# Writing out the projection and attention loops, spreading the keys' angle tables, and reordering loads and gathers in a four-layer conditioned block

## The chip, the cores and the metric

The kernel is one program on one core of one Trainium2 chip. Its metric is the device time of one execution in microseconds (us). A core has five engines that run their own instruction streams and meet at semaphores: TensorE (PE, whose weight loads the profile shows apart as PEld), VectorE (DVE), ScalarE (ACT), GpSimd (POOL) and SyncE (SP). SP starts most transfers here; POOL starts the gathers, which pick rows of a table by indices that lie on the chip.

## The reference

Four layers with residual sums work on x of shape 32 x 32 x 512 (32 sequences of 32 tokens), in float32.

```python
# layer 0: attention with a paged cache; 32 query heads, 8 key heads, head size 128
q, k, v = x@Wq.T, x@Wk.T, x@Wv.T           # 4096, 1024, 1024 columns
q, k = rope(rmsnorm(q, wq), pos), rope(rmsnorm(k, wk), pos)
kc, vc = k_cache[block_table], v_cache[block_table]      # 16 pages of 32 rows for each sequence
scores = q·concat(kc, k) * SCALE, masked beyond cache_seqlens
x = x + (softmax(scores)·concat(vc, v)) @ Wo.T
# layer 1: gated MLP (1376 wide); each sequence adds its own rank-16 terms
hid = silu(x@Wg.T + lora_gate) * (x@Wu.T + lora_up)
x = x + hid@Wd.T + lora_down
# layer 2: rank-16 residual by sequence; layer 3: dense 512x512 plus a rank-32 term by sequence
x = x + 16/16 * lora(x, A2, B2);  x = x + x@W3.T + 0.5 * lora(x, A3, B3)
```

## The kernel before

Products in float32 are made as three products: each operand is split into a rounded part (suffix _hi, written by ACT or POOL) and the rest (_lo, a subtraction on DVE or POOL), and PE adds lo·hi, hi·hi and hi·lo in PSUM (`product3`, lines 121 to 123). No scheduler orders the work: every engine's stream is written out by hand in blocks, each with one function for each engine, and a block ends with a barrier of all engines.

**Projection** (`project_qkv`). Twelve tiles of 512 output columns (8 of queries, 2 of keys, 2 of values), each for 8 tiles of 128 tokens. A pair of query or key tiles is 16 steps. In a step PE makes twelve 512-wide products and, three steps later, four transposes (L382). ACT squares (L451), scales (L461), and copies the transposes out (L472); DVE multiplies by the cosine and sine tables (L563, L567) and makes the mean square (L573 to L579); POOL adds the two halves (L622). Pair 0 is written out, pairs 1 to 3 are a loop (`Fori`), and pair 4 (the keys) is written out again. Between pairs 0 and 1 DVE runs `later()`: the four halves of the keys' cosine and sine tables (`tables(1, 1.0)`, L545, L547) and seven small index computations.

**Attention** (`attend`). 32 sequences x 8 key heads = 256 units, 16 to a pass of two sequences. Pass 0 is written out, passes 1 to 14 are a `Fori` loop on each engine, pass 15 is written out. In a unit PE makes six score products (L121 to L123), five transposes of the probabilities (L835, L838) and five products with values (L850, L851). POOL splits one query tile for each unit (L785 q_hi, L787 q_lo), four units ahead of PE, and, between those, once for each sequence copies four row numbers and issues four gathers of key pages (L205, L210) and four of value rows (L218, L223). SP issues the other key pages, the query tiles, the new values and the stores of the outputs. In the last pass SP then issues the first two tiles of output weights (L655) and the first half of two output tiles (L662).

**Output projection** (`project_out`). Eight steps k, with buffers 0 and 1 in turn; DVE counts its splits in `lo_done`, eight for each k. POOL gathers the A tables of layer 1 here.

**Tail** (`tail`). Layers 1 to 3 for two halves of the tokens. Half 0 is written out, half 1 is the body of a loop. For each of 11 blocks f of the MLP, PE makes the gate and up products (`gate`), then adds the low-rank terms from the gathered B rows (`gate_rank`, L1392), ACT applies silu (L1548), DVE multiplies (L1635). `gate(f)` uses weight buffer f % 2 and PSUM banks that the multiplication of block f - 2 must have left. The four gathers of B rows (b_gu0 to b_gu3) stand first on POOL in the tail (L1185), and `gate_rank` waits for all four. The split of block 2's weights stands on ACT behind the silu of block 0 (L1518) and on DVE behind its multiplication (L1603).

## Time and profile before

| what | us |
|---|---|
| median of 3 runs | 1468.07 (1467.19 to 1468.63) |
| profiled execution, its own time | 1469.24 |
| its span, first to last instruction | 1467.4 |
| PE busy / DVE busy / ACT busy / POOL busy | 1410.2 / 1029.0 / 911.0 / 833.8 |

The span is what the trace shows; the execution's own time is 1.84 us longer, which lies around the span. The attention takes the stretch from about 326 to 990 us, the projection what is before it, the output projection 990 to 1174, the tail the rest. An engine's idle time is shown with what ended it; "issue" stands where no releaser is seen in the records. Gathers are issued by POOL as DMA_INDIRECT, and their issue counts as POOL's busy time.

### The profile page before, as it was taken

Reading aid. Unit: us, or ns where it says so; the run is one execution under the profiler, and the core shown is the slowest. Engines: PE = TensorE matmul, PEld = TensorE weight load, DVE = VectorE, ACT = ScalarE, POOL = GpSimd, SP = SyncE. Lnnn points to the kernel's source line nnn. Section 1 sums busy time; section 2 is a strip of 40 time slices with the busy share of each in tenths; the row PEclk is TensorE's granted clock in tenths of the full one; section 3 lists DMA queues with packets and bytes.
Section 4 is the critical chain, followed back from the end, with each engine's and each line's share of the span. In section 5 each row is a group of like instructions: output and inputs, shape, how many; then the busy total and the mean of one; then the engine's idle time right before and its main releaser. Section 6 shows DMA issues by size and latency. Waiting matters only on the chain. (4 is left out here: it accounts for less than half of the span.)

```text
span 1467.4 us, 32046 instructions
## 1 busy us (share of the span) xinstructions
PE 1410.2 (96%) x9304; PEld 1255.5 (86%) x9304; DVE 1029.0 (70%) x2344; ACT 911.0 (62%) x2166; POOL 833.8 (57%) x1127
## 2 busy tenths in 40 slices
PE   5999999999999999999999999989999989999999
PEld 3878888878999999999999999987888867877787
DVE  8989999708999999989999998966233223344324
ACT  5878888737888888878888887865224033232321
POOL 6646566547787787777878777727100055463500
PEclk8999999999999999999999999999999999999999
DMA  5222325287898889888888987948440053264311
GB/s 170 87 87 115 143 86 199 79 304 238 278 298 280 270 267 288 289 267 270 271 286 286 297 276 243 285 182 326 187 161 12 0 201 116 70 196 133 116 51 58
DMA packets 194528, 284.96 MB, mean 194 GB/s; under 512 B 17441, under 2 KB 153377, under 8 KB 188962
## 3 DMA queue, kind: packets, MB, share of 16 engines
q1 hardware_dynamic: 163490, 184.27, 38.4%
q0 software_dynamic: 30976, 99.90, 20.2%
q8 instruction: 34, 0.56, 0.2%
q14 instruction: 28, 0.23, 0.1%
HBM read 240.06 MB, written 44.04 MB: 194 GB/s over the span
## 5 line engine op out<-in xcount | busy, mean ns | idle before, releaser
L850 PE MATMUL ps<-probs_t,v_pages 128*128 128x128 f32 x2048 | 273.3, 277 | 4.8 <-DMA v_pages<-in_v_rows,v_rows_now 2.9
L901 ACT ACTIVATE probs<-probs,low 128x544 f32<-128x544 f32 x256 | 192.1, 750 | 112.2 <-DVE low L945 110.0
L850 PEld LDWEIGHTS ps<-probs_t,v_pages 128*128 128x128 f32 x2048 | 251.3, 193 | 8.8 <-DMA v_pages<-in_v_rows,v_rows_now 3.1
L938 DVE TENSOR_TENSOR k_lo<-k_pages,k_hi 128x576 fp32r<-128x576 f32 x256 | 198.5, 776 | 43.9 <-ACT k_hi L878 43.9
L121 PE MATMUL ps<-k_hi,q_lo 128*128 128x272 f32 x512 | 172.1, 336 | 16.2 <-DVE k_lo L938 7.8
L945 DVE CUSTOM_DVE_ANT_0 probs<-ps,mask 128x544 f32<-128x544 f32 x256 | 182.9, 714 | 0.0
L932 DVE TENSOR_SCALAR probs<-probs,inv 128x544 f32<-128x544 f32 x256 | 149.2, 583 | 38.4 <-PE ps L123 4.8
L878 ACT ACTIVATE k_hi<-k_pages 128x576 fp32r<-128x576 f32 x256 | 170.6, 667 | 4.8 <-DMA k_pages<-in_k_pages 3.9
L121 PE MATMUL ps<-w_qkv_hi,x_lo 128*128 128x512 f32 x384 | 160.3, 417 | 9.7 <-POOL w_qkv_lo L606 8.3
L223 POOL DMA_INDIRECT v_pages<-in_v_rows,v_rows_now x128 | 130.4, 1018 | 58.5 <-issue 31.6
L210 POOL DMA_INDIRECT k_pages<-in_k_pages,k_rows_now x128 | 130.4, 1019 | 55.2 <-issue 29.3
L622 POOL TENSOR_TENSOR turned<-m 128x512 f32<-128x512 f32 x80 | 103.1, 1289 | 102.9 <-ACT normed L461 67.1
L886 ACT ACTIVATE probs_t<-ps 128x512 f32<-128x512 f32 x256 | 147.9, 578 | 17.2 <-PE ps L838 17.2
L835 PE MATMUL ps<-consts,probs 128*128 128x128 f32 x1024 | 155.6, 275 | 0.0
L123 PE MATMUL ps<-w_qkv_lo,x_hi 128*128 128x512 f32 x384 | 152.4, 397 | 0.0
L122 PE MATMUL ps<-w_qkv_hi,x_hi 128*128 128x512 f32 x384 | 151.6, 395 | 0.0
L123 PE MATMUL ps<-k_lo,q_hi 128*128 128x272 f32 x512 | 150.6, 294 | 0.0
L122 PE MATMUL ps<-k_hi,q_hi 128*128 128x272 f32 x512 | 150.2, 293 | 0.0
L787 POOL TENSOR_TENSOR q_lo<-q,q_hi 128x128 fp32r<-128x128 f32 x256 | 136.5, 533 | 20.5
L785 POOL CAST q_hi<-q 128x128 fp32r<-128x128 f32 x256 | 112.6, 440 | 26.7 <-POOLq L302 11.6
L835 PEld LDWEIGHTS ps<-consts,probs 128*128 128x128 f32 x1024 | 124.0, 142 | 0.3 <-DVE probs L932 0.2
L121 PEld LDWEIGHTS ps<-k_hi,q_lo 128*128 128x128 f32 x512 | 98.6, 193 | 22.1 <-issue 13.5
(158 smaller groups left out, 3260.6 us busy)
## 6 DMA issues: line engine op xcount, KB each, us to landing
k_pages<-in_k_pages SPq DMA_DIRECT2D x384, 128.0 KB
q_scratch<-k_pages SPq DMA_DIRECT2D x8, 2048.0 KB, 7.3
q<-q_scratch SPq DMA_DIRECT2D x32, 512.0 KB
o_scratch<-o_t SPq DMA_DIRECT2D x32, 512.0 KB
o_in<-o_scratch SPq DMA_DIRECT2D x16, 1024.0 KB, 8.8
w_qkv<-in_w_qkv SPq DMA_DIRECT2D x11, 1024.0 KB, 8.9
w_gu<-in_w_gu SPq DMA_DIRECT2D x22, 512.0 KB, 4.1
k_pages<-k_scratch SPq DMA_DIRECT2D x64, 128.0 KB
```

What stands on the lines that cost most here:

```text
L121: nc.tensor.matmul(dst, ll, rh, start=start, stop=False)
L122: nc.tensor.matmul(dst, lh, rh, start=False, stop=False)
L123: return nc.tensor.matmul(dst, lh, rl, start=False, stop=stop)
L787: nc.gpsimd.tensor_tensor(q_lo[slot][:, :], q[n][:, h, :], q_hi[slot][:, :], ALU.subtract)\
L835: nc.tensor.transpose(ps[:, (4 + b) * BANK + c * P:(4 + b) * BANK + c * P + P], src[:, CHUNK[c]:CHUNK[c] + P], ident)
L850: nc.tensor.matmul(dst, vg[n][:, c, h * D:h * D + D], pt[b][:, c, :], start=(c == 0), stop=False)
L878: nc.scalar.activation(k_hi[j % RING][:, :, :], kg[n][:, :, h, :], ACT.Copy).then_inc(k_hi_done, 1)
L886: nc.scalar.activation(pt[b][:, :, :].rearrange("p c x -> p (c x)"), bank(ps, 4 + b), ACT.Copy)
L901: nc.scalar.activation(p[:, :], p[:, :], ACT.Exp, bias=low[b][:, 0:1], scale=-1.0, accum_out=tot[b][:, :]).then_inc(exp_done, 1)
L932: nc.vector.tensor_scalar(p[:, :], p[:, :], inv[j % 2][:, 0:1], None, ALU.mult).then_inc(prob_done, 1)
L938: nc.vector.tensor_tensor(k_lo[j % RING][:, :, :], kg[n][:, :, h, :], k_hi[j % RING][:, :, :], ALU.subtract)\
L945: nc.vector.tensor_tensor_reduce(out=pr[j % PROBS][:, :].rearrange("p (g x) -> p g x", g=2), in0=score_banks(j), in1=mask[j // HK][:, :].r ...
```

## The change

The loops of the projection and of the attention are written out on every engine, so that counts and addresses are constants where they were registers. DVE makes the four halves of the keys' tables one at a time behind steps 6, 9, 12 and 15 of pair 1, and the index computations after the last pair; POOL's first gather of values waits for those. SP issues the first output weights only when the last sequence's values have arrived. Buffers 0 of the output weights and outputs live on to the end, and b_gu0 to b_gu2, both b_dn and one a2 tile are views into them; POOL gathers b_gu0 to b_gu2 in the output projection, as soon as the splits of k = 6 have read these buffers. In half 0 of the tail, ACT and DVE split block 2's weights ahead of block 0's silu.

```diff
-        def pairs(eng, body, later=lambda: None):
-            body(0, True, 0)
-            later()
-            with eng.Fori(1, PAIRS_Q) as it:
-                body(it, False, 0)
-            body(PAIRS_Q, False, 1)
+        def pairs(eng, body):
+            for it in range(PAIRS):
+                body(it, it == 0, it // PAIRS_Q)
...
+                KEY_TABLES = {6: 0, 9: 1, 12: 2, 15: 3}
...
+                        if it == 1 and j in KEY_TABLES:
+                            last = table_part(1, 1.0, KEY_TABLES[j])
+                            if KEY_TABLES[j] == 3:
+                                then(last)
...
-                pairs(dve, body, later)
+                pairs(dve, body)
+                rows()
...
-                pool.wait_ge(mul_done, QK_STEPS)
+                pool.wait_ge(rows_done, 1)
                 gather_values(nc, pool, a, t, kv, kv["v0"], 0, 0)
...
         def pairs(eng, body, last=False):
-            body(0, True, False)
-            with eng.Fori(1, PAIRS - last) as it:
-                body(it, False, False)
-            if last:
-                body(PAIRS - 1, False, True)
+            for it in range(PAIRS):
+                body(it, it == 0, last and it == PAIRS - 1)
...
                     if last:
+                        sp.wait_ge(v_in[1], PAIRS * 16 * KCH)
                         for n in range(2):
                             load_out_w(sp, a, wo, n, n)
...
                 gather_table(nc, pool, a, tf, "a_down")
+                pool.wait_ge(lo_done, (HK - 1) * PER_K)
+                for g in range(3):
+                    gather(nc, pool, a, tf, tf["b_gu"][g], "b_gu", I_NOW_G + g, tf["b_gu_in"])
...
+    from_o = wo["o"][0][:, :, :, :].rearrange("p b r s -> p (b r s)")
+    from_w = wo["w"][0][:, :, :].rearrange("p r e -> p (r e)")
...
+        "b_gu": [from_o[:, 0:FPAD], from_o[:, FPAD:2 * FPAD], from_w[:, 0:FPAD]],
+        "b_dn": [from_o[:, 2 * FPAD + g * HID:2 * FPAD + g * HID + HID] for g in range(2)],
+        "a2_0": from_w[:, FPAD:FPAD + HID],
...
-                    for g in range(GPH2):
+                    for g in range(3 if first else 0, GPH2):
                         gather(nc, pool, a, tf, b_gu[g][:, :], "b_gu", I_NOW_G + g, b_gu_in)
...
-                    for f in range(1 if first else 0, 2):
+                    for f in range(1 if first else 0, 3 if first else 2):
                         split_gate(h, first, f)
...
-                        if f + 2 < FCH:
+                        if f + 2 < FCH and not (first and f == 0):
                             split_gate(h, first, f + 2)
...
+                    if first:
+                        rest_gate(h, 2)
                     for f in range(FCH):
```

On POOL in the attention, the end of a loop pass before: splits for units 2 and 3 of the next sequence's queries, then the jump back to the pass's start (q_hi and q_lo are the parts of a query tile, k_rows_now the four row numbers of a gather).

```order
L205 COPY k_rows_now1<-k_rows 128x4
L206 REGISTER_ALU
L210 DMA k_pages1<-in_k_pages,k_rows_now1 128x256 x4
L113 REGISTER_ALU
L785 CAST q_hi2<-q_0 128x128
L786 REGISTER_ALU
L787 TENSOR_TENSOR q_lo2<-q_0,q_hi2 128x128
L785 CAST q_hi3<-q_0 128x128
L786 REGISTER_ALU
L787 TENSOR_TENSOR q_lo3<-q_0,q_hi3 128x128
L719 REGISTER_ALU
L719 COMPARE_AND_BRANCH
```

The same place of one pass now:

```order
L205 COPY k_rows_now1<-k_rows 128x4
L210 DMA k_pages1<-in_k_pages,k_rows_now1 128x256 x4
L785 CAST q_hi2<-q_0 128x128
L787 TENSOR_TENSOR q_lo2<-q_0,q_hi2 128x128
L785 CAST q_hi3<-q_0 128x128
L787 TENSOR_TENSOR q_lo3<-q_0,q_hi3 128x128
```

The work is in the same order; register arithmetic and the jump are gone. Over the whole program order lists 290 rows on POOL before and 771 now, on PE 2,893 and 5,387, on all five engines 5,030 and 11,615.

On POOL at the border from the output projection to the tail (the branches), the gathers before:

```order
L1185 DMA stage1<-in_a_down,tail_rows_now 128x176 x16
L1000 UNCONDITIONAL_BRANCH
L1323 UNCONDITIONAL_BRANCH
L1185 DMA b_gu0<-in_b_gu,tail_rows_now 128x1408
L1185 DMA b_gu1<-in_b_gu,tail_rows_now 128x1408
L1185 DMA b_gu2<-in_b_gu,tail_rows_now 128x1408
L1185 DMA b_gu3<-in_b_gu,tail_rows_now 128x1408
L1185 DMA stage0<-in_a3,tail_rows_now 128x128 x16
```

And now (o_in0 and w_out0 are the buffers that b_gu0 to b_gu2 are views of):

```order
L1197 DMA stage1<-in_a_down,tail_rows_now 128x176 x16
L1197 DMA o_in0<-in_b_gu,tail_rows_now 128x1408 x2
L1197 DMA w_out0<-in_b_gu,tail_rows_now 128x1408
L1000 UNCONDITIONAL_BRANCH
L1336 UNCONDITIONAL_BRANCH
L1197 DMA b_gu3<-in_b_gu,tail_rows_now 128x1408
L1197 DMA stage0<-in_a3,tail_rows_now 128x128 x16
```

Three of the four gathers that the tail began with now stand in the block before it.

## Rows read from the trace of the kernel before

**Rows 1.** The page: engines' busy time, share, instructions, whole span.

```profile
PE 1410.2 (96%) x9304; PEld 1255.5 (86%) x9304; DVE 1029.0 (70%) x2344; ACT 911.0 (62%) x2166; POOL 833.8 (57%) x1127
```

**Rows 2.** Timeline, PE, end of pair 0: start, duration, operation, [idle before <- releaser].

```profile
75.35 0.60 PE L382 MATMUL ps<-consts,normed 128*128 128x128 f32 x4
...
78.53 0.60 PE L382 MATMUL ps<-consts,normed 128*128 128x128 f32 x4
...
84.69 0.97 PE L382 MATMUL ps<-consts,normed 128*128 128x128 f32 x4 [2.80 <-ACT k_pages L472]
...
89.52 0.60 PE L382 MATMUL ps<-consts,normed 128*128 128x128 f32 x4
```

**Rows 3.** Timeline, DVE, the same place: a step's start, then later()'s first and last.

```profile
73.00 0.69 DVE L563 TENSOR_TENSOR m<-ps,v_pages 128x512 f32<-128x512 f32 x1 [0.22 <-ACT sq L451]
...
75.87 0.66 DVE L545 SCALAR_TENSOR_TENSOR v_pages<-trig,norm_w 128x512 f32<-128x512 f32 x1
...
79.35 0.17 DVE L594 CAST cached_len<-ints 128x32 f32<-128x32 int32 x1
```

**Rows 4.** Timeline, POOL, one loop pass of the attention: the gathers' index copies.

```profile
510.48 0.18 POOL L205 COPY k_rows_now<-k_rows 128x4 int32 x1
...
522.61 0.18 POOL L218 COPY v_rows_now<-v_rows 128x4 int32 x1
...
530.34 0.18 POOL L205 COPY k_rows_now<-k_rows 128x4 int32 x1
...
542.82 0.18 POOL L218 COPY v_rows_now<-v_rows 128x4 int32 x1
```

**Rows 5.** Timeline, POOL and PE, in that pass.

```profile
516.83 0.75 POOL L787 TENSOR_TENSOR q_lo<-q,q_hi 128x128 fp32r<-128x128 f32 x1
...
517.68 0.37 PE L121 MATMUL ps<-k_hi,q_lo 128*128 128x272 f32 x1 [0.46 <-issue]
```

**Rows 6.** Timeline, last attention pass: PE, then SP.

```profile
965.76 0.27 PE L838 MATMUL ps<-consts,probs 128*32 128x128 f32 x1
...
968.19 0.27 PE L838 MATMUL ps<-consts,probs 128*32 128x128 f32 x1
971.32 1.21 PE L850 MATMUL ps<-probs_t,v_pages 128*128 128x128 f32 x8 [2.85 <-DMA v_pages<-in_v_rows,v_rows_now]
...
977.75 0.27 PE L838 MATMUL ps<-consts,probs 128*32 128x128 f32 x1
```

**Rows 7.** Timeline, SP, last attention pass.

```profile
949.87 2.55 SPq L655 DMA_DIRECT2D w_out<-in_w_out  x2
```

**Rows 8.** Windows of 5 us: each engine's busy time, then PEclk, DMA share, GB/s.

```profile
970.00:975.00 5.00, 3.68 (x21) 3.62 (x22) 1.91 (x7) 1.41 (x3) 0.00 (x0) 0.73 0.16 49
```

**Rows 9.** Timeline, start of the tail: POOL, PE, ACT, DVE, PE.

```profile
1175.45 0.94 POOL L1185 DMA_INDIRECT b_gu<-in_b_gu,tail_rows_now  x1 [142.30 <-POOLq L1000]
...
1190.62 3.69 PE L1392 MATMUL ps<-t_gu,b_gu 64*128 64x128 f32 x32 [4.59 <-DMA b_gu<-in_b_gu,tail_rows_now]
...
1192.65 0.60 ACT L1548 ACTIVATE gated<-ps 128x512 f32<-128x512 f32 x1 [14.52 <-PE ps L1392]
...
1193.29 0.69 DVE L1635 TENSOR_TENSOR gated<-gated,ps 128x512 f32<-128x512 f32 x1 [15.49 <-ACT gated L1548]
...
1195.51 0.50 PE L121 MATMUL ps<-x_space,w_space 128*128 128x512 f32 x1 [1.20 <-DVE w_space L1603]
```

**Rows 10.** Chain that ended last, PE at block 2's low-rank products: start, duration, what.

```profile
1201.27 1.09 PE ps L1392 x16
```

**Rows 11.** Tile b_gu: its eight gathers, from issue to landing.

```profile
DMA to landing us min/median/max: 4.4/8.1/11.0
```

**Rows 12.** Timeline, DVE, output projection: its last splits of k = 6.

```profile
1111.01 3.09 DVE L1087 TENSOR_TENSOR o_lo<-o_in,x_space 128x512 fp32r<-128x512 f32 x5
```

**Rows 13.** The page's DMA queues: packets, MB, share of 16 engines' span.

```profile
q8 instruction: 34, 0.56, 0.2%
q14 instruction: 28, 0.23, 0.1%
```

More of the change, by code:

```diff
@@ L334, in load @@
                       .then_inc(w_in[n], 16)
-                with sp.Fori(1, PAIRS) as it:
+                for it in range(1, PAIRS):
                     for n in range(2):
@@ L540, in _, with table_part @@
                 half = D // 2
-                def tables(kind, f):
-                    wgt = lambda h: normw[:, kind, h * half:h * half + half].unsqueeze(1).to_broadcast([P, TILES, half])
-                    for h in range(2):
-                        nc.vector.scalar_tensor_tensor(out=cos_w[kind][:, :, h * half:h * half + half], in0=trig[:, 1, :, :],
-                                                       scalar=f, in1=wgt(h), op0=ALU.mult, op1=ALU.mult)
-                        last = nc.vector.scalar_tensor_tensor(out=sin_w[kind][:, :, h * half:h * half + half],
-                                                              in0=trig[:, 0, :, :], scalar=f if h else -f, in1=wgt(1 - h),
-                                                              op0=ALU.mult, op1=ALU.mult)
-                    then(last)
-                tables(0, -SCALE)
+                def table_part(kind, f, i):
+                    h, sine = i // 2, i % 2
+                    wgt = normw[:, kind, (h ^ sine) * half:(h ^ sine) * half + half].unsqueeze(1)
+                    dst = (sin_w if sine else cos_w)[kind][:, :, h * half:h * half + half]
+                    return nc.vector.scalar_tensor_tensor(out=dst, in0=trig[:, 1 - sine, :, :], scalar=-f if sine and not h else f,
+                                                          in1=wgt.to_broadcast([P, TILES, half]), op0=ALU.mult, op1=ALU.mult)
+                for i in range(4):
+                    last = table_part(0, -SCALE, i)
+                then(last)
+                KEY_TABLES = {6: 0, 9: 1, 12: 2, 15: 3}
                 def body(it, first, kind):
@@ L579, in body, with rows @@
                         nc.vector.reciprocal(inv_ms[b][:, :], ms[b][:, :]).then_inc(inv_done, 1)
-                def later():
-                    tables(1, 1.0)
+                        if it == 1 and j in KEY_TABLES:
+                            last = table_part(1, 1.0, KEY_TABLES[j])
+                            if KEY_TABLES[j] == 3:
+                                then(last)
+                def rows():
                     nc.vector.scalar_tensor_tensor(
@@ L637, in _, with out_weights @@
                     gather_keys(nc, pool, a, t, kv, n, n)
-def out_weights(nc, sem, ctx):
-    sb = lambda name, shape, dt=F32: ctx.enter_context(nc.sbuf_tensor(name, shape, dt, side="right"))
+def out_weights(nc, sem, kept, ctx):
+    sb = lambda name, shape, n: (ctx if n else kept).enter_context(nc.sbuf_tensor(f"{name}{n}", shape, F32, side="right"))
+    w0, o0 = sb("w_out", [P, REP, HID], 0), sb("o_in", [P, BATCH, REP, SEQ], 0)
     return {
-        "w": [sb(f"w_out{n}", [P, REP, HID]) for n in range(2)],
-        "o": [sb(f"o_in{n}", [P, BATCH, REP, SEQ]) for n in range(2)],
+        "w": [w0, sb("w_out", [P, REP, HID], 1)],
+        "o": [o0, sb("o_in", [P, BATCH, REP, SEQ], 1)],
         "o_st": [sem(f"o_st{n}") for n in range(2)],
@@ L1123, in tail_first @@
     gu_t = [sb(f"gu_t{g}", [P, CH, P]) for g in range(GPH2)]
+    from_o = wo["o"][0][:, :, :, :].rearrange("p b r s -> p (b r s)")
+    from_w = wo["w"][0][:, :, :].rearrange("p r e -> p (r e)")
+    assert 2 * FPAD + 2 * HID <= BATCH * REP * SEQ and FPAD + HID <= REP * HID
     return {
+        "b_gu": [from_o[:, 0:FPAD], from_o[:, FPAD:2 * FPAD], from_w[:, 0:FPAD]],
+        "b_dn": [from_o[:, 2 * FPAD + g * HID:2 * FPAD + g * HID + HID] for g in range(2)],
+        "a2_0": from_w[:, FPAD:FPAD + HID],
+        "b_gu_in": sem("b_gu_in"),
         "stage": [sb(f"stage{n}", [P, SEQ_H, width]) for n, width in enumerate(STAGE_W)],
@@ L1232, in tail @@
         dn_lo = [sb(f"w_dn_lo{n}", [P, HID], F32R) for n in range(2)]
-        b_gu = [sb(f"b_gu{g}", [P, FPAD]) for g in range(GPH2)]
-        b_dn = [sb(f"b_dn{g}", [P, HID]) for g in range(GPH)]
-        a2 = [sb(f"a2_{g}", [P, HID]) for g in range(GPH)]
+        assert GPH2 == 4 and GPH == 2
+        b_gu = tf["b_gu"] + [sb("b_gu3", [P, FPAD])]
+        b_dn = tf["b_dn"]
+        a2 = [tf["a2_0"], sb("a2_1", [P, HID])]
         b3 = sb("b3", [P, HID])
@@ L1636, in body @@
                           .then_inc(hid_done, 1)
-                        if f + 2 < FCH:
+                        if f + 2 < FCH and not (first and f == 0):
                             rest_gate(h, f + 2)
```

13 lines of the change are left out of this document (7 added, 6 removed).

## The prediction

> **What bounds the kernel now.** The page says PE, busy 96% of the span [rows 1], so I read PE's waits first, and then the timeline at each place where PE stops. Four stops bear on the change: the end of pair 0 in the projection [rows 2], one place in every pass of the attention [rows 5], the last pass of the attention [rows 6] and the start of the tail [rows 9]. Between them the projection and the tail run at PE's own pace; there a shorter loop on another engine buys nothing.
>
> The attention is different, and the page hides it. PE stops for 0.46 us before the scores of a unit, put down to "issue", and at that moment POOL has just ended the split q_lo that these scores need: 516.83 + 0.75 = 517.58, PE goes on at 517.68 [rows 5]. POOL's index copies give its pace. From a copy of key rows to the next copy of value rows it takes 522.61 - 510.48 = 12.13 us in one half of a pass and 542.82 - 530.34 = 12.48 us in the other [rows 4]; from value rows to key rows 530.34 - 522.61 = 7.73. So a sequence takes POOL 19.86 us without the long interval. PE's unit takes 968.19 - 965.76 = 2.43 us [rows 6], 19.44 us for eight. POOL, busy 57% over the span, is the bound here, by 0.4 us a sequence.
>
> **The change part by part.** Four terms.
>
> A, the keys' tables. PE's transposes follow each other in 78.53 - 75.35 = 3.18 us, but after pair 0 in 84.69 - 78.53 = 6.16 and 89.52 - 84.69 = 4.83 [rows 2]. The excess over two steps is 10.99 - 6.36 = 4.63 us: a stop of 2.80 and a slower step behind it. It comes from DVE, which runs eleven operations between the pairs, from 75.87 to 79.52 [rows 3], while PE's copies out wait. Now a table part of about 0.6 us (0.66 with its tail) stands behind every third step, and DVE waits 0.22 us in each step [rows 3]: three steps give back 0.66. So a part is caught up before the next comes. Bounds of its cost: nothing, or, if each delay goes straight to PE, 4 x 0.6 = 2.4 us. I take 0.2, near the first, since the stop of 2.80 was less than the 3.65 us that caused it. A = 4.63 - 0.2 = 4.4 us, from 2.2 to 4.6.
>
> The seven index operations (3.65 - 4 x 0.6 = 1.2 us) go behind the last pair. DVE has nothing then but clearing buffers, and POOL reaches the gather that now waits for them only after four weight subtractions for the last value tile, which itself follows the last pair. Zero; uncovered, 1.2 us and the two operations of the step that now also precede the gather, some 3 us. Behind that gather on POOL stand the first key gathers, which wait for the keys' store anyway.
>
> B, the attention's loop. The jump back of a pass lies in the long interval, and in nothing else do the two halves of a pass differ on POOL: 12.48 - 12.13 = 0.35 us. The loop has 14 passes and 13 jumps back; 13 x 0.35 = 4.6 us. Register arithmetic beside the splits costs POOL nothing that I can see: the halves have it alike, and a key-to-value interval holds six splits, four gathers and their waits in either. Bounds: zero, if POOL's wait only moves; 30 sequences x (19.86 - 19.44) = 12.6 us above, plus the jumps' 4.6, which is POOL at PE's pace (a rival, below). I take 4.6. The projection's loop has two jumps, and PE's step there is its own work: zero, at most 2 x 0.35.
>
> The Trainium skill (Runtime: NRT & Kernel Launch, Instruction fetch mechanics) says that a taken branch to code outside the two pages held makes the engine wait for a fetch. By the time of a code packet below that would be at least 0.84 us, or 13 x 0.84 = 10.9 us for B. The 0.35 us of the rows is less than a packet, so the sum goes by the rows.
>
> C, the last values. PE waits 2.85 us for gathered values and then runs slower: two units take 977.75 - 968.19 = 9.56 us where 2 x 2.43 = 4.86 are due [rows 6], 4.7 us in excess. SP had issued the output weights at 949.87 [rows 7], just as POOL issued these gathers, and from 970 to 975 us the transfers are over (share 0.16) and PE's granted clock is 0.73 [rows 8], a mean over stretches at its two levels, 1.2 and 2.4 GHz, after a stop of 2.85 us. With the new wait the gathers go first; the bytes are the same, so the weights end about when all of it ended before, some 971 us, 20 us ahead of the barrier at 990. Behind SP's wait stand only those loads and the last two stores, which wait for outputs later still. C = 4.7; zero at least, if the gathers land no sooner.
>
> D, the start of the tail. Gate blocks 0 and 1 end at 1190.62 - 4.59 = 1186.03, and block 2 begins at 1195.51 [rows 9]: 9.48 us, with the low-rank products of blocks 0 and 1 between. Now three gathers are issued when the splits of k = 6 end, 1111.01 + 3.09 = 1114.10 [rows 12], 60 us ahead. The fourth is issued first, where b_gu0 stood, at 1175.45 [rows 9]; the slowest gather seen took 11.0 us with three others beside it, the quickest 4.4 [rows 11], so it lands between 1179.9 and 1186.5, and with 2.2 MB less in the queue nearer the first. Block 2's weights are split ahead. Then its PSUM banks decide: low-rank products 1.09 [rows 10], silu 0.60, multiplication 0.69 [rows 9], 0.1 for the hand-overs, 2.5 in all. D = 9.48 - 2.5 = 7.0. Bounds: 7.3 if only PE's two groups of 1.09 count; 4.6 if just the idle time goes.
>
> Sum: 4.4 + 4.6 + 4.7 + 7.0 = 20.7 us. Against the profiled execution, 1469.24, that is 1448.5; that execution is 1.17 above the median of the runs, so I forecast 1468.07 - 20.7 = 1447.4 us.
>
> **The rivals.**
>
> Code loading (slower). The written-out code is 2.3 times the old by rows, PE's 1.86 times. Code comes by two queues; a packet takes its engine 0.002 x 16 x 1467.4 / 34 = 1.38 us on q8 and 0.001 x 16 x 1467.4 / 28 = 0.84 on q14 [rows 13], roughly, as the shares are rounded. If q8 is PE's, the change adds 0.86 x 34 = 29 packets. If each stops PE in the attention, where its code grows and the transfers are dense, that costs 29 x 1.38 = 40 us: 1447 + 40 = 1487. From 15 of the 29 on (20.7 / 1.38) the kernel is slower. For it: a loop needs a pass's code once, the new code all of it. Against it: pass 0, written out before too, shows no stop on PE that another engine does not explain, nor does the first half of the tail. For the code to stop PE it must come later than it is needed, and PE's instructions lie in order.
>
> POOL at PE's pace (faster). If constants also shorten POOL's splits, or its waits behind DVE fall otherwise, the attention goes at 2.43 us a unit: 12.6 us more, 1434.8. Against it: no wait of POOL for DVE is touched, and pass 15, written out before too, shows splits as long as the loop's.
>
> A wait takes the place of the one removed (less gain). Either POOL loses at its own code what it saved at the jumps (B gone: 1452.0), or the gathers land as late as before, or the weights late at the output projection (C gone: 1452.1); both: 1456.7. For it: POOL has no slack in the attention, and any hole in it is PE's.
>
> That the order is not as told is no rival: POOL's and SP's streams show the moved rows.
>
> **How the numbers follow.** Forecast 0.62, its own range 1443 to 1451.5. POOL at PE's pace, fully or in part, 0.10. B or C missing, 0.18. Code loading 0.10, of it 0.07 to the slower side and 0.03 with part of the stops. From these the range for 8 in 10 runs from 1438 to 1457. What a measurement can tell from no change is about 0.2%, 2.9 us. Faster by more than that, below 1465.1: 0.62 + 0.10 + 0.18 + 0.01 = 0.91; within it 0.02; slower 0.07.
>
> **What would show each step.** A: PE's transposes 3.2 us apart through pairs 0 and 1, no stop of 2.80. B: all of POOL's key-to-value intervals near 12.1 us and sequences near 19.86; PE still stops in the middle of a pass, as POOL remains the bound. Intervals near 11.7 would speak for the second rival, holes in PE or POOL that nothing explains for the first. C: no wait for values in the last pass, output weights there before the barrier. D: block 2 about 2.5 us behind block 1, with no wait for b_gu. The prediction is wrong if the instruction queues' packets lie under stops, or if POOL's pace changes by itself.

## The result, and the profile after

The changed kernel takes 1451.14 us (median of 20 runs, 1448.57 to 1469.28), the kernel before, timed beside it, 1465.73 us (20 runs, 1462.82 to 1472.15). The ratio is 0.9913, with a 95% interval from 0.9893 to 0.9932, so the gain is 12.8 us by the ratio (0.0087 x 1465.73) and 14.6 us between the medians. The forecast was 1447.4 us in a range from 1438 to 1457, from a gain of 20.7.

The profiled execution of the changed kernel took 1448.57 us with a span of 1446.8; that of before, 1469.24 and 1467.4. Their difference is 20.7 us, the forecast's sum to the decimal, and that is an accident of two executions: the changed kernel's was the shortest of its 20, that of before lay 3.5 us above its median. Of the 48 further runs of the kernel before that are on record with their granted clock, the 31 with a clock below 0.990 took 1468.1 us at the median and the 17 others 1465.0; the traced execution had 0.986, so the rows from which the terms were read hold stretches at the lower clock that many runs of the same kernel have less of. A second trace of the changed kernel (the first run below) was of a typical execution, 1451.14 us. The stages of all three, each between two rows of PE in its timeline (the projection from its first to its last transposes, the attention from its first to its last transposes of new probabilities, 256 units):

| stage, us | before | after | after, second trace |
|---|---|---|---|
| start to the first transposes | 31.18 | 30.10 | 30.23 |
| projection (A) | 258.86 | 256.03 | 256.06 |
| from there to the attention | 44.57 | 44.67 | 45.67 |
| attention, first 8 intervals | 23.42 | 25.78 | 26.78 |
| attention, next 239 (B) | 605.30 | 596.95 | 597.83 |
| attention, last 8 (C) | 24.09 | 20.15 | 20.15 |
| to the tail's first product | 187.48 | 186.28 | 186.30 |
| tail, to its last group of products (D) | 285.74 | 280.04 | 279.54 |

All four stages got shorter, each by another amount than its term, and one got longer that no term held.

The page after, PE's share and the code queues, answering to [rows 1, 13] (queue, packets, MB, share of 16 engines):

```profile
PE 1401.7 (97%) x9304; PEld 1249.6 (86%) x9304; DVE 1026.7 (71%) x2344; ACT 911.6 (63%) x2166; POOL 832.1 (58%) x1127
...
q8 instruction: 74, 1.21, 0.3%
q14 instruction: 77, 0.63, 0.1%
```

The code packets are 2.2 and 2.8 times as many: 40 more on q8 and 49 more on q14, where the forecast counted 29 more for PE. Whether they stop anybody is answered below.

PE's transposes after, in the timeline, around the table parts (start, duration, engine, line, operation, and in brackets the idle time before and what ended it), answering to [rows 2]:

```profile
109.26 0.60 PE L379 MATMUL ps<-consts,normed 128*128 128x128 f32 x4
113.33 0.63 PE L379 MATMUL ps<-consts,normed 128*128 128x128 f32 x4 [0.73 <-ACT k_pages L469]
116.57 0.60 PE L379 MATMUL ps<-consts,normed 128*128 128x128 f32 x4
119.75 0.60 PE L379 MATMUL ps<-consts,normed 128*128 128x128 f32 x4
123.85 0.63 PE L379 MATMUL ps<-consts,normed 128*128 128x128 f32 x4 [0.76 <-ACT k_pages L469]
```

The stop of 2.80 us between the pairs is gone; two of the four parts now stop PE, by 0.73 and 0.76 us, and the step is 4.07 and 4.10 us instead of 3.18.

The tail's start after, as the chain that ended last takes it (start, us, what), answering to [rows 9]:

```profile
1161.10 8.90 DMA w_gu<-in_w_gu
...
1170.03 1.06 ACT w_space L1531
1171.09 1.04 ACT dn_t L1224 x2
...
1172.14 1.28 ACT L1561
...
1173.44 0.61 ACT gated L1561
...
1174.07 0.70 DVE gated L1650
...
1174.90 0.47 PE ps L121
```

There is no wait for b_gu any more. Gate block 1 ends at 1171.03 and block 2 begins at 1174.90, 3.87 us later where it was 9.48. The chain shows why not 2.5: the load of block 2's weights landed at 1170.0, and the split, two copies of ACT and a table load (L1561, 1.28 us) stood ahead of block 0's silu.

POOL's timeline after, in the middle of the attention, answering to [rows 4, 5]:

```profile
473.11 0.30 POOL L785 CAST q_hi<-q 128x128 fp32r<-128x128 f32 x1
473.48 0.75 POOL L787 TENSOR_TENSOR q_lo<-q,q_hi 128x128 fp32r<-128x128 f32 x1
474.18 0.29 POOL L785 CAST q_hi<-q 128x128 fp32r<-128x128 f32 x1
474.55 0.46 POOL L787 TENSOR_TENSOR q_lo<-q,q_hi 128x128 fp32r<-128x128 f32 x1
474.95 0.82 POOL L785 CAST q_hi<-q 128x128 fp32r<-128x128 f32 x1
475.85 0.45 POOL L787 TENSOR_TENSOR q_lo<-q,q_hi 128x128 fp32r<-128x128 f32 x1
```

DVE's timeline over the same microseconds:

```profile
473.42 0.50 DVE L932 TENSOR_SCALAR probs<-probs,inv 128x544 f32<-128x544 f32 x1
473.83 0.72 DVE L945 CUSTOM_DVE_ANT_0 probs<-ps,mask 128x544 f32<-128x544 f32 x1
...
474.68 0.94 DVE L938 TENSOR_TENSOR k_lo<-k_pages,k_hi 128x576 fp32r<-128x576 f32 x1
475.55 0.15 DVE L926 RECIPROCAL inv<-total 128x1 f32<-128x1 f32 x1
475.83 0.78 DVE L932 TENSOR_SCALAR probs<-probs,inv 128x544 f32<-128x544 f32 x1
```

POOL's key-to-value intervals are 12.06 us almost everywhere and its sequences 19.78 (20.20 and 19.85 by turns before). PE still stops once in a sequence: the product that needs the subtraction of 0.75 us starts at 474.34, just behind its end, and that unit takes 2.75 us instead of 2.43. But the same cast takes 0.29 us at one place and 0.82 at another, the same subtraction 0.46 and 0.75, and on DVE k_lo 0.75 or 0.94 and the scaling of the probabilities 0.50 or 0.78. The long ones of one engine lie where the other has an operation at the same time: the subtraction of 0.75 us beside a scaling, the cast of 0.82 beside k_lo; the scaling of 0.78, in turn, lies beside a subtraction of 0.45. From 400 to 600 us 65 of POOL's 69 long operations (casts above 0.30 us, subtractions above 0.47, copies above 0.20) overlap a k_lo, a mask or a scaling on DVE, and 39 of DVE's 40 long ones (k_lo above 0.77, scaling above 0.53) overlap one of POOL's. Of POOL's 112 short ones 65 overlap too, as in many meetings only one of the two is longer; the search for the scores' minimum (CUSTOM_DVE_ANT_0), which reads the scores from PSUM, takes 0.70 to 0.72 us throughout. The forecast read POOL's rows alone and missed this.

### The profile page after: what moved, and what is told of

Its sections match the earlier page's. It is cut to its first block and busy times, and to the rows that moved or that the text cites. A ratio compares the mean times of both kernels' runs of the same rounds, so it can differ in the third digit from the quotient of the medians.

```text
span 1446.8 us, 29398 instructions
## 1 busy us (share of the span) xinstructions
PE 1401.7 (97%) x9304; PEld 1249.6 (86%) x9304; DVE 1026.7 (71%) x2344; ACT 911.6 (63%) x2166; POOL 832.1 (58%) x1127
## 5 line engine op out<-in xcount | busy, mean ns | idle before, releaser
L787 POOL TENSOR_TENSOR q_lo<-q,q_hi 128x128 fp32r<-128x128 f32 x256 | 141.1, 551 | 20.5
L785 POOL CAST q_hi<-q 128x128 fp32r<-128x128 f32 x256 | 105.9, 414 | 24.5 <-POOLq L299 11.7
```

The costliest lines, as they stand in the source:

```text
L787: nc.gpsimd.tensor_tensor(q_lo[slot][:, :], q[n][:, h, :], q_hi[slot][:, :], ALU.subtract)\
```

## The experiments

The theory after the first trace was that the four stages' gains belong to the four parts of the change, as forecast, and that POOL's jump is B's price. The rival was that B comes from elsewhere. The runs below are given as median, ratio to the kernel before with its interval, and the stages of their trace that bear on the question.

**The changed kernel again**, no edit.

> The changed kernel once more, beside runs of the kernel before on the same chip. If the four terms as the first pair of traces has them (20.6 us of span) are the change, the ratio is near 0.986 and the stages repeat: attention 642.9 us from its first to its last transpose of new probabilities, tail 280.0 us. If the kernel's typical run is what the 20 runs say, the ratio is near 0.991 (12.8 us), and a second trace, if it is a longer one than 1446.8 us, shows in which stage an ordinary run of it is longer. If the code that is now read once comes late in some executions, the extra time stands in the projection or the attention as stops of PE or POOL that no releaser explains, at another place than in the first trace.

Measured: 1451.18 us, 0.9912 [0.9889, 0.9934]; the trace is in the table above. The typical execution is longer than the first one traced by 2.5 us, of which 2.0 lie at the attention's start and just before it and 0.9 in its middle, less 0.5 in the tail. No stop of PE or POOL stands at another place. What differs is PE's clock behind the same stops: it is at its lower level from 345.1 to 348.5 us in the first trace and from 345.4 to 352.2 in the second, and from 898.3 to 901.7 in the second alone.

**The attention as a loop again**, then on one engine alone.

```diff
-            for it in range(PAIRS):
-                body(it, it == 0, last and it == PAIRS - 1)
+            body(0, True, False)
+            with eng.Fori(1, PAIRS - last) as it:
+                body(it, False, False)
+            if last:
+                body(PAIRS - 1, False, True)
```

In the two runs on one engine the other engines keep the written-out form (`if eng is not LOOPED:`).

> The attention's passes 1 to 14 are a loop again; all else as changed. Theory (a jump costs POOL 0.35 us and POOL is the bound): every second key-to-value interval of POOL is 12.4 to 12.5 us again, the others 12.06 to 12.13, the attention 13 x 0.35 = 4.6 us longer than in the changed kernel, 1453 against 1448.5. Rival (the gain in the attention comes from elsewhere, such as when transfers land, and written-out code costs something by its loading): the same time as the changed kernel or less, with the attention within 1.5 us of its 642.9.

> Only POOL runs the attention's passes 1 to 14 as a loop; PE, DVE, ACT and SP are written out. Theory of the forecast (POOL's jump is the price): the whole of the loop's cost, the attention as in the second run of this study, 10 us over the changed kernel's 643 to 645. Rival (it is DVE: in the loop the first mask of a pass is followed by 0.28 us of idle time on DVE, and POOL's splits and DVE's two-input operations stretch each other where they meet): 5 us or less, the rest with DVE.

> Only DVE runs the attention's passes 1 to 14 as a loop. Theory of the forecast (the jump of POOL is the price): nothing, 643 to 645 us of attention. Rival (DVE's own register arithmetic and its wait behind the first mask of a pass delay the scores' minimum, and shift DVE against POOL): 3 to 10 us longer.

Measured:

| looped on | median | ratio | next 239 intervals |
|---|---|---|---|
| none (second trace) | 1451.18 | 0.9912 [0.9889, 0.9934] | 597.83 |
| all engines | 1460.39 | 0.9966 [0.995, 0.9983] | 607.55 |
| POOL alone | 1451.76 | 0.9893 [0.9877, 0.9909] | 597.71 |
| DVE alone | 1459.90 | 0.9949 [0.9932, 0.9966] | 606.96 |

B is real, some 9 us by undoing it, twice its term; and its mechanism as forecast falls. With all engines looped the key-to-value intervals are 12.06 and 12.13 by turns, not 12.4 to 12.5 as the theory had it; what grows is every second value-to-key interval, 8.33 instead of 7.72. POOL's thirteen jumps cost nothing that shows. Nearly the whole price is DVE's. With POOL looped, the cast behind the jump starts a little late and ends on time (POOL's timeline, one sequence apart; the jump lies ahead of the fourth row):

```profile
477.74 0.46 POOL L795 TENSOR_TENSOR q_lo<-q,q_hi 128x128 fp32r<-128x128 f32 x1
478.14 0.82 POOL L793 CAST q_hi<-q 128x128 fp32r<-128x128 f32 x1
...
497.52 0.46 POOL L795 TENSOR_TENSOR q_lo<-q,q_hi 128x128 fp32r<-128x128 f32 x1
497.94 0.81 POOL L793 CAST q_hi<-q 128x128 fp32r<-128x128 f32 x1
```

From subtraction to cast it is 0.42 us instead of 0.40, and the cast is 0.01 shorter: in both sequences it lies beside DVE's k_lo. With DVE looped, the two masks of a pass in DVE's timeline are:

```profile
473.72 0.50 DVE L969 TENSOR_SCALAR mask<-consts,cached_len 128x544 f32<-128x544 f32 x1
474.25 0.51 DVE L940 TENSOR_SCALAR probs<-probs,inv 128x544 f32<-128x544 f32 x1
...
493.58 0.50 DVE L969 TENSOR_SCALAR mask<-consts,cached_len 128x544 f32<-128x544 f32 x1
494.37 0.50 DVE L940 TENSOR_SCALAR probs<-probs,inv 128x544 f32<-128x544 f32 x1 [0.28 <-DVE mask L969]
```

and in the changed kernel, where the column of the lengths is a constant:

```profile
470.55 0.48 DVE L961 TENSOR_SCALAR mask<-consts,cached_len 128x544 f32<-128x544 f32 x1
471.06 0.50 DVE L932 TENSOR_SCALAR probs<-probs,inv 128x544 f32<-128x544 f32 x1
```

From mask to scaling it is 0.51 us written out, 0.53 and 0.79 in the loop, with 0.04 more ahead of each mask: some 0.4 us in a pass. It is not DVE's jump: the trace has that branch at 491.62 us, two microseconds ahead of the mask, and no idle time of DVE there. In the 0.28 us behind the mask, which ends at 494.08, the trace has two register operations, at 494.12 and 494.21, ahead of the scaling at 494.37; written out, there are none. A pass is longer by more, 20.38 + 19.85 = 40.23 against 2 x 19.78 = 39.56, so 0.67. The rest fits POOL's and DVE's operations meeting at other places, as POOL's value-to-key intervals show, which are 8.33 instead of 7.72 in every second sequence; it was not measured apart. Over 14 passes 0.67 makes 9.4 us.

**One cast less on POOL.** ACT makes q_hi of one head in eight, in the time in which it waits for DVE.

```diff
-                    nc.gpsimd.tensor_copy(q_hi[slot][:, :], q[n][:, h, :]).then_inc(q_hi_done, 1)
...
+                    if h in ACT_HEADS:
+                        pool.wait_ge(q_act_done, (it * 2 + n) * len(ACT_HEADS) + ACT_HEADS.index(h) + 1)
+                    else:
+                        nc.gpsimd.tensor_copy(q_hi[slot][:, :], q[n][:, h, :]).then_inc(q_hi_done, 1)
...
+                        ahead(cast_q, it, j, Q_AHEAD, last)
                         act.wait_ge(low_done, u + 1)
```

> The cast q_hi of one query tile of eight (head 1 of each sequence) is made by ACT ahead of its wait for the scores' minimum, instead of by POOL; all else as changed. Theory (POOL is the bound of the attention and has no wait in a sequence of 19.78 us): POOL's sequence is shorter by the cast and its hand-over, 0.4 us or more, PE's pace of 19.44 takes over, the stop of 0.3 us in each sequence goes: some 30 x 0.34 = 10 us, 1441. Rival (POOL's pace is set by where its splits meet DVE's operations, not by how many there are, so the remaining splits stretch): 0 to 3 us, 1448 to 1451.

Measured: 1456.18 us, 0.9922 [0.9905, 0.9939], 5 us slower than the changed kernel. A sequence takes 20.15 us instead of 19.78, with one operation less on POOL. Both expectations fall, and with them the reading that POOL is the bound and a shorter POOL the cure. DVE's timeline shows one place of the loss, the mask and the scaling behind it:

```profile
473.21 0.53 DVE L978 TENSOR_SCALAR mask<-consts,cached_len 128x544 f32<-128x544 f32 x1
473.77 0.70 DVE L949 TENSOR_SCALAR probs<-probs,inv 128x544 f32<-128x544 f32 x1
```

The scaling behind a mask that was 0.50 is 0.70; POOL issues a gather beside it. From 400 to 600 us DVE waits for no engine in this run, and PE stops 0.18 us nine times until DVE has copied o_t; no stop ends with the cast that ACT took over. The new theory: in the attention's steady part neither POOL nor DVE waits for another engine, and each stretches the other; DVE has next to no slack (units of 2.36 us without a meeting, 473.42 - 471.06, and 0.3 for the mask make 8 x 2.36 + 0.3 = 19.2 of PE's 19.44), so what the meetings cost DVE comes out at PE.

**The mask off DVE.** ACT makes it in two halves, as relu of a steep line whose offset DVE computes once for all sequences.

```diff
+                    nc.scalar.activation(mask[b % 2][:, i * width:i * width + width],
+                                         t["c"][:, C_KEY + i * width:C_KEY + i * width + width], ACT.Relu,
+                                         bias=beyond[:, b:b + 1], scale=STEEP).then_inc(mask_done, 1)
...
-                            nc.vector.tensor_scalar(mask[n][:, :], t["c"][:, C_KEY:C_VROW],
-                                                    t["seqf"][:, bass.ds(it * 2 + n, 1)], BIG, ALU.is_ge, ALU.mult)\
-                              .then_inc(mask_done, 1)
```

> ACT makes each sequence's mask, in two halves ahead of its waits for the scores' minimum (relu of a steep line instead of a comparison; a steep value of 2^100 instead of 1e30 for masked keys), and DVE no longer does; all else as changed. Theory (DVE sets the pace of the attention: 8 x 2.36 + 0.35 for the mask, and the rest where it and POOL stretch each other): a sequence without the mask takes DVE 0.35 us less than 19.78, so 19.43 to 19.44, which is PE's pace; 30 x 0.34 = 10 us, 1441. Rival (POOL is the bound by itself, as the forecast had it): POOL's intervals stay 12.06 and 7.72, the time 1450 to 1452. Third way (another meeting of POOL and DVE is longer, as with the cast on ACT): 1453 or more.

Measured: 1444.81 us, 0.984 [0.9822, 0.9859], 6.4 below the changed kernel. In the trace the attention's middle is 594.37 us, 3.5 below the second trace, and its first eight intervals 24.41, 2.4 below. Work taken off DVE helps where work taken off POOL did not, which points to DVE's pace; the size is not yet 10, and POOL's index copies show why (POOL's timeline, first part and last part of the same run):

```profile
560.54 0.18 POOL L218 COPY v_rows_now<-v_rows 128x4 int32<-128x4 int32 x1
568.01 0.71 POOL L205 COPY k_rows_now<-k_rows 128x4 int32<-128x4 int32 x1
580.77 0.18 POOL L218 COPY v_rows_now<-v_rows 128x4 int32<-128x4 int32 x1
...
669.91 0.19 POOL L205 COPY k_rows_now<-k_rows 128x4 int32<-128x4 int32 x1
681.68 0.18 POOL L218 COPY v_rows_now<-v_rows 128x4 int32<-128x4 int32 x1
689.40 0.19 POOL L205 COPY k_rows_now<-k_rows 128x4 int32<-128x4 int32 x1
```

A sequence takes 580.77 - 560.54 = 20.23 us in the one part and 689.40 - 669.91 = 19.49 in the other, with the same instructions. In the first the key index copy is 0.71 us instead of 0.19, lying beside DVE's k_lo, and the same meeting is there again a sequence later. The change comes with a hole of 2.02 us between two gathers of values, which ends at 625 us; every trace has two such holes, and nothing in the records explains them. 19.49 is PE's pace. In the part at 20.23 POOL is the bound: DVE now waits there, 0.52 us for PE's products, and PE stops 0.49 us in each sequence in front of the product that needs q_lo.

**The last values.** The wait of SP is taken out.

```diff
-                        sp.wait_ge(v_in[1], PAIRS * 16 * KCH)
```

> SP no longer waits for the last sequence's values before it issues the first output weights; all else as changed. Theory (the weights' transfer delayed the gathers): PE's wait for v_pages is back, 2.5 to 3 us, with a slower clock behind it; 3.5 to 4.7 us longer in the attention's last pass, 1452 to 1453 against 1448.5. Rival (the values now land in time for another reason, POOL issuing them earlier as the attention is shorter): no wait for v_pages, the time of the changed kernel within 1 us.

Measured: 1455.77 us, 0.9934 [0.9922, 0.9947]. PE's wait is back (PE's timeline):

```profile
964.92 1.16 PE L849 MATMUL ps<-probs_t,v_pages 128*128 128x128 f32 x8 [2.31 <-DMA v_pages<-in_v_rows,v_rows_now]
```

The last eight intervals take 21.98 us against 20.15, so 1.8 us for a wait of 2.31; the granted clock stays at its full level behind this one. The median is 4.6 above; of the other 2.8 the trace shows 0.9 at the attention's start and 0.8 in its middle, which the edit doesn't touch and which differ from run to run.

**The tail's start.** All four gathers and the split go back to their old places.

```diff
-                for g in range(3):
-                    gather(nc, pool, a, tf, tf["b_gu"][g], "b_gu", I_NOW_G + g, tf["b_gu_in"])
...
-                    for g in range(3 if first else 0, GPH2):
+                    for g in range(GPH2):
...
-                    for f in range(1 if first else 0, 3 if first else 2):
+                    for f in range(1 if first else 0, 2):
...
-                        if f + 2 < FCH and not (first and f == 0):
+                        if f + 2 < FCH:
...
-                    if first:
-                        rest_gate(h, 2)
```

> All four gathers of B rows are issued in the tail again and block 2's weights are split behind block 0's silu; all else as changed (the views into kept buffers too). Theory (D is these two edits): gate block 2 begins 9.5 us behind the end of block 1 where it is 3.8 us in the changed kernel, 5.7 us longer, 1454 against 1448.5. Rival (part of D comes from the 2.2 MB less in the queue or from where buffers lie): 2 us longer or less.

Measured: 1459.45 us, 0.9948 [0.9936, 0.9961]. Block 2 begins 20.56 us after the tail's start, against 14.94 and 14.44 in the two traces of the changed kernel and 20.61 before: D is these two edits. The tail is 287.73 us, 2.0 longer than before too, and that is PE's clock behind the stop (PE's timeline, then a window: span, PE busy, PEld, DVE, ACT, POOL, granted clock, DMA share, GB/s):

```profile
1184.52 0.63 PE L122 MATMUL ps<-x_space,w_space 128*128 128x512 f32 x1
1184.95 0.63 PE L123 MATMUL ps<-x_space,w_space 128*128 128x512 f32 x1
...
1189.02 0.39 PE L122 MATMUL ps<-x_space,w_space 128*128 128x512 f32 x1
1189.25 0.40 PE L123 MATMUL ps<-x_space,w_space 128*128 128x512 f32 x1
```

```profile
1180.00:1185.00 5.00, 3.81 (x29) 3.32 (x28) 3.04 (x4) 3.93 (x7) 3.78 (x5) 0.50 0.19 46
```

A product is 0.43 us apart instead of 0.23 for ten products, at a granted clock of 0.50, the lower of the two levels. In the trace of before the clock fell behind this stop too, with a mean of 0.51 from 1190.7 to 1194.1 us, but that covered only the low-rank products, and it was back when block 2 began; here it is low from 1178.0 to 1188.2.

**The rest of D.** The load of block 2 is issued at the end of the output projection, and a one-column silu at the tail's start brings the table load forward.

```diff
+                sp.wait_ge(tf["w_lo_done"], 1)
+                load_gate(sp, a, tf, 2)
...
-                        if not first or f >= 2:
+                        if not first or f >= 3:
...
+                    if first:
+                        nc.scalar.activation(warm[:, :], t["x"][:, 0, 0:1], ACT.Silu)
```

> SP issues the load of block 2's weights at the end of the output projection, as soon as block 0's split has read the buffer, and ACT runs a one-column silu at the start of the tail, so that its table load comes there; all else as changed. Theory (the part of D that was missed is this load, which landed at 1170.0 beside the gathers, and behind it the table load of 1.28 us): gate block 2 begins 2.2 to 2.5 us behind the end of block 1 instead of 3.8, no wait of ACT for w_gu, 1.3 to 1.6 us shorter in the trace. Rival (the gathers only slow another load of the tail instead, or the multiplication waits for something else): the tail, 279.5 to 280.0 us, stays within 0.5.

Measured: 1451.88 us, 0.9899 [0.9883, 0.9915]. Block 2 begins 2.67 us behind block 1 (PE's timeline, block 1's end at the first row):

```profile
1178.04 0.71 PE L1408 MATMUL ps<-t_gu,o_in 64*128 64x128 f32 x8
...
1180.71 0.47 PE L121 MATMUL ps<-x_space,w_space 128*128 128x512 f32 x1 [0.62 <-DVE gated L1655]
```

The load and the table together were the cause, and the forecast's 2.5 was near the right floor. The traced execution took 1456.58 us, the longest of its five; its excess lies in the attention's middle, 602.24 us, where some sequences take 20.28 us, though the edit touches nothing there. Yet the tail is 281.05 us, not shorter either. Each product with the tiles of hidden values now takes 0.2333 us instead of 0.2271 (mean of 348), 2.2 us in all, with no stop between them. What the edit changed for these products is where the tiles behind the new one-column tile lie, those of the hidden values among them.

**The keys' tables** go back between the pairs, with the index operations.

```diff
-                        if it == 1 and j in KEY_TABLES:
-                            last = table_part(1, 1.0, KEY_TABLES[j])
...
-                pairs(dve, body)
-                rows()
+                def later():
+                    for i in range(4):
+                        last = table_part(1, 1.0, i)
+                    then(last)
+                    rows()
+
+                body(0, True, 0)
+                later()
+                for it in range(1, PAIRS):
+                    body(it, False, it // PAIRS_Q)
```

> DVE makes the keys' tables and the index operations between pairs 0 and 1 again; all else as changed. Theory (the stop of 2.80 and the slower step, 4.63 us in all, are back, and the spread parts cost 1.9 us at steps 9 and 12 in the changed kernel): 2.7 us longer than the changed kernel's typical 1451.2, so 1453.9. Rival (the parts cost nothing and the 1.9 us are something else): 4.6 us longer, 1455.8.

Measured: 1453.18 us, 0.9907 [0.9885, 0.9928]. The median is 2.0 above the changed kernel's, the ratio a little below it, so the times alone don't tell. The trace does: the projection is 258.69 us against 256.03 and 256.06, with steps of 6.08 and 4.81 us at the pair's end: 2.66 us, the theory's number within 0.1.

**Three together**: the mask on ACT, the early load and silu, and the table parts behind steps 6 and 15 of pairs 1 and 2; then the same with a silu tile of 16 columns.

```diff
-                KEY_TABLES = {6: 0, 9: 1, 12: 2, 15: 3}
+                KEY_TABLES = {(1, 6): 0, (1, 15): 1, (2, 6): 2, (2, 15): 3}
...
-        warm = sb("warm", [P, 1])
+        warm = sb("warm", [P, 16])
```

> The mask on ACT, block 2's load and the silu table early, and the keys' table parts behind steps 6 and 15 of pairs 1 and 2 instead of steps 6, 9, 12 and 15 of pair 1. If the three are independent: 10 us from the mask, 1.5 from the tail, 1.9 from the table parts, 1438. If the mask brings nothing: 1448.

> As the kernel with all three, but the small tile of the early silu is 16 columns wide instead of one, so that the tiles of the hidden values that are allocated behind it shift by 64 bytes and not by 4. Theory (the shift by one column is what made each product of the two down projections take 0.233 us instead of 0.227, and so took back the gain at the tail's start): a down projection's stretch, from the last low-rank products of the gate to the next stop, is 0.8 us shorter each, the tail 279.4 us instead of 281.0, the time 1439.5. Rival (the longer products come from the loads or the splits having moved, not from where the tiles lie): the tail stays at 281.0. In either case, if DVE's pace without the mask holds, sequences of 19.5 us.

Measured: 1441.16 us, 0.9839 [0.9802, 0.9875], and 1443.49 us, 0.9818 [0.9803, 0.9833]. Both beat both kernels, the changed one by 8 to 10 us. In the first the attention's middle is 588.30 us, in sequences of 19.47 to 19.64 apart from the two holes, and between these PE has no idle time left (a window of it; the order is as above):

```profile
400.00:560.00 160.00, 160.00 (x1377) 159.01 (x1376) 149.35 (x395) 139.82 (x345) 125.81 (x211) 1.00 0.91 289
```

The second fell into the 20.2 us mode for five sequences (middle 593.55). Its products with the hidden values take 0.2291 us and the tail 279.55 us instead of 281.00: only the small tile's width differs between the two kernels, so where the tiles behind it lie is the cause, and the theory gets 1.45 of its 1.6 us. The table parts stop PE nowhere at the new steps; the gain shows in the second of the two runs, projection 254.32 us or 1.7 less, while the first lost 1.6 over the projection's first three steps, as the run with POOL's loop did too.

## Why the prediction came out as it did, step by step

**A, term mis-sized.** Forecast 4.4, measured 2.8 (258.86 - 256.03), 2.66 by undoing it. The stop of 2.80 went as told. The step that failed is "a part is caught up before the next comes", with its 0.2 us: the parts cost 1.9. Not all steps have the same slack: those behind steps 6 and 15 cost nothing, those behind 9 and 12 stop PE for ACT's copies. DVE's 0.22 us of waiting in a step [rows 3] was no measure of that.

**B, right sign, wrong engine.** Forecast 4.6 for POOL's jump; measured 8.4 between the first traces and 9 to 10 by undoing it, of which POOL's jump is none. In the steady passes it is 20.20 + 19.85 - 2 x 19.78 = 0.49 us a pass, 6.9 over 14; the rest of the 8.4 lies mostly around the two holes, behind which PE is at the lower clock in the trace of before (641.2 to 644.6 and 904.0 to 907.4 us) and not in the first trace of the changed kernel. The step that failed is "The jump back of a pass lies in the long interval, and in nothing else do the two halves of a pass differ on POOL" [rows 4]. They differ in where DVE meets POOL, since the scaling behind DVE's first mask of a pass came 0.28 us later. The price was in the trace of before, 14 times (DVE's timeline, in the half of the pass with the long interval):

```profile
533.74 0.50 DVE L961 TENSOR_SCALAR mask<-consts,cached_len 128x544 f32<-128x544 f32 x1
534.52 0.50 DVE L932 TENSOR_SCALAR probs<-probs,inv 128x544 f32<-128x544 f32 x1 [0.28 <-DVE mask L961]
```

That the forecast's own signs for B then showed, intervals near 12.1 us and sequences near 19.86, was luck: POOL's pace did become even, but not for the reason given. The forecast weighed waits on PE and POOL only, as PE's stop ended with POOL's q_lo [rows 5]; that q_lo of 0.75 us, with its twins of 0.46 beside it, was the sign to look at who made it long. The rival of POOL at PE's pace did not come about; it needed DVE relieved, not POOL.

The Trainium skill (SBUF — State Buffer, Who interferes with whom) says that DVE and GpSimd share a pair of ports to SBUF, that a DVE operation with two inputs in SBUF contends with a GpSimd operation that reads SBUF, and that a DVE operation in a two-port mode, which a scaling by a scalar can enter, contends too: whoever issues first keeps the pair for the whole instruction while the other waits. The trace agrees as to which operations take part: k_lo and the scaling are the DVE operations that POOL's 0.75 to 0.82 us meet, and DVE's own stretched ones are the same two. In which mode the scaling runs no run shows, and who issued first can't be read from the starts: the scaling of 0.78 us starts at 475.83, 0.02 ahead of the subtraction of 0.45 that lies beside it, and yet it is the one that is longer.

By the rule on branches that the prediction weighed (the Trainium skill, Runtime: NRT & Kernel Launch, Instruction fetch mechanics) B would have been 10.9 us for POOL's jumps, if their targets lay outside the two pages held, which no run shows. The size is near what the loop costs; the place is not, as POOL's loop alone changed the middle by less than 1 us.

**C, right path, term mis-sized.** 24.09 - 20.15 = 3.9 of 4.7; no wait for values is left. Undoing it costs 1.8 us in that stage, which is what the wait itself is worth. The step that failed is the "4.7 us in excess" of two units, taken whole as the wait's price [rows 6, 8]: the other part is mostly the slower clock behind the stop (a mean of 0.57 from 972 to 976 us before), which came in the trace of before and not when the wait was put back. The last stop, for DVE's o_t, is 1.79 us now and was 1.19.

**D, term mis-sized.** 9.48 - 3.87 = 5.6 of 7.0, and 6.8 with the load early. The step that failed is "block 2's weights are split ahead. Then its PSUM banks decide": the split moved ahead, but not the load that it waits for, which SP issues at the tail's start behind three others; the table load was not in the sum of 2.5 either. The moved gather left what the forecast wanted: b_gu3 is not waited for.

**What no term held.** The attention's first eight intervals are 23.42 us before and 25.78 to 28.04 in the ten traces that keep the mask on DVE, so 2.4 to 4.6 us are given back there. POOL waits 5.50 us for the second sequence's key pages at 344.21, 4.15 before, though SP issues the twelve in the same 12.70 us. PE's stop for the same sequence ends at 345.42 and is 3.29 us instead of 1.95, and behind it the clock falls to its lower level, which it doesn't there before: that one unit takes 7.43 us instead of 4.64. The instruction queues move three packets in the 24 us up to there (322 to 346), and three in 326 to 347.5 before, which gives no sign that code delays the pages. With the attention's loop back it is 27.10, with the tables back 26.34, without SP's wait 27.65, so none of these parts alone is the cause; the projection's written-out loop and the place of the new buffers were not tried. Why the pages land later stays open. So does in which stage an ordinary run of the kernel before is shorter than the one that was traced, by 3.5 us; the granted clocks in the section on the result point to the stretches at the lower level behind stops, but only one run of that kernel has a trace.

**Code loading** stops nobody in the attention's steady part: with all of it written out, PE is busy 160.00 of 160 us. The effect to which the forecast gave a chance of 0.10 is in none of the traces read here.

So the median lies 3.7 us above the forecast, inside the likeliest case's own range of 1443 to 1451.5 by a hair, and part of that is luck. Between the first two traces A, C and D came out 3.8 us below their terms together and B 3.8 above, and the start-up's 2.4 were made up by 1.1 at the start and 1.2 at the output projection that no term held either. Between ordinary runs the gain is 14.6: the start-up costs a little more, and the trace of before was long.

## What to carry to other kernels

Where two engines' operations of one kind have two lengths, read both engines over the same microseconds before naming the bound: the one that is waited for may be stretched by the other. A loop's price can stand in the idle time behind instructions whose operands or waits hang on the loop's register, on any engine, and not at the jump: here it was 0.28 us behind DVE's mask. A stop's price read from one trace can hold a slower clock that the next execution hasn't; undoing the edit shows what is left without it. When a split is moved ahead of its old place, follow it back to the load that feeds it, and move that too.

## What the runs showed of the hardware that was not expected

- POOL and DVE in step: the same instructions run in sequences of 19.49 or 20.2 us within one execution, 19.78 and 20.15 in other kernels, each steady over many sequences, until a hole shifts one engine against the other. A POOL with one cast less in a sequence gave the longer one.
- A product with the hidden values takes 0.2271, 0.2291 or 0.2333 us, by where its tiles lie: 0.2270 or 0.2271 in the eleven traces without the small tile, 0.2291 with the tiles behind it shifted by 16 columns, 0.2333 by one column. Whether the shift of the hidden values or of another tile behind it does it was not told apart.
- Behind the same stop of PE (4.59 and 4.42 us, for b_gu) the granted clock was at its lower level from 1190.7 to 1194.1 us in one trace and from 1178.0 to 1188.2 in the other: none or ten of block 2's products at half speed, 2.0 us that come or don't.
